# A 5x5 depthwise convolution and a grouped pointwise mix as one product on gathered 2x4-pixel patches

## The edit

The convolution and the mix become one product. Every image is cut into patches of 2x4 pixels, shifted by two columns, so that 8 channels times 8 pixels of a patch are 64 rows; the same 64 rows of the patch to the right (read from DRAM one element further on) fill the other 64 partitions. Eight output channels times the 8 pixels of an output patch are 64 output columns, three blocks of patch rows cover the 5x5 window, and both batches lie in one moving operand of 256 columns. A pair of channel groups fills the two halves of the array's columns. `conv(q)` is a chunk: 4 of a tile's 16 groups, 12 matmuls; 4 chunks make a tile, 24 chunks the whole.

ACT writes a qkv tile by patch into `PATCH`, SP stores it in DRAM (`store_patches`) and gathers it back with 4 DMAs (`take_patches`). The tap windows, 8 shifted 4x44 copies of the zero-padded taps for each channel, are spread through DRAM (`spread_weights`) at the start; ACT waits for that before its first diagonals. POOL places a tile's windows and multiplies them with the pointwise weights (`place_taps`, `mix_taps`). Chunks with q are clipped at 0 by DVE and moved into the q layout by SP (`store_q`, 4 DMAs each), the others are transposed on PE (`conv_by_pixel`). BN's scale is multiplied into `WPR` once. The order of tiles becomes `(2, 4, 0, 3, 5, 1)`, with both batches of a tile in turn (`MADE`), and `after(n, j)` places the steps of attention and the next qkv tiles behind chunks; `LAST` is what follows the last chunk. The projection is added in two parts of two head tiles each.

```diff
-ORDER = (2, 3, 4, 5, 0, 1)
+ORDER = (2, 4, 0, 3, 5, 1)
+MADE = ((0, 0), (1, 0), (0, 1), (1, 1), (2, 0), (2, 1), (3, 0), (3, 1), (4, 0), (4, 1), (5, 0), (5, 1))
+CHUNKS = 4
...
+        def after(n, j):
+            steps = {(0, 1): [("qkv", 4)], (0, 2): [("states", 0)], (0, 3): [("qkv", 5)],
+                     (1, 0): [("states", 1)], (1, 1): [("qkv", 6)], (1, 3): [("qkv", 7)],
+                     (2, 0): [("raw", 6)], (2, 1): [("states", 2), ("qkv", 8)], (2, 2): [("raw", 7), ("states", 3)], (2, 3): [("qkv", 9)],
+                     (3, 0): [("raw", 8)], (3, 1): [("qkv", 10)], (3, 2): [("raw", 9)], (3, 3): [("qkv", 11)],
+                     (4, 0): [("attend", 0), ("attend", 1)], (4, 1): [("attend", 2), ("attend", 3)],
+                     (4, 2): [("attend", 4), ("attend", 5)], (4, 3): [("attend", 6), ("attend", 7), ("states", 4)],
+                     (5, 0): [("project", 0), ("project", 1), ("states", 5)], (5, 1): [("states", 6), ("attend", 8)],
+                     (5, 2): [("project", 2), ("project", 3), ("states", 7)], (5, 3): [("project", 4), ("project", 5)]}
+            return steps.get((n, j), [])
+        LAST = [("attend", 9), ("attend", 10), ("project", 6), ("project", 7), ("attend", 11), ("attend", 12), ("attend", 13),
...
+            def spread_weights():
+                sp.wait_ge(S["ld_taps"], 16 * QT)
+                for t in range(QT):
+                    for c in range(2):
+                        for y in range(2):
+                            sp.dma_start(tap_rows[c, t * P:(t + 1) * P, PATCH_W * y:PATCH_W * y + PATCH_W, :], tapped(t, HD * y + PATCH_W * c)).then_inc(S["st_taps"], 16)
...
+            spread_weights()
...
+            def store_patches(k):
+                sp.wait_ge(S["pad_rd"], 4 * k + 4)
+                sp.dma_start(patch_rows[k, 0:P * 8 * AREA].rearrange("(p m) -> p m", p=P), PATCH[k % 3].rearrange("p y x a b -> p (y x a b)")).then_inc(st_patch[k % 3], 16)
+            def take_patches(k, half):
+                n, b = MADE[k]
+                sp.wait_ge(st_patch[k % 3], 16 * (k // 3 + 1))
-                        sp.dma_start(rep_flat[32 * s:32 * s + 32, n % 2, i], pad_flat[32 * i:32 * i + 32, ORDER[n % QT], s:s + SPAN]).then_inc(ld_rep[n % 2], 16)
+                    sp.wait_ge(S["cv_ps"], CHUNKS * (n - 2) + 2 * half + 2)
+                for c in range(2):
+                    rows = patch_rows[k, c:c + P * 8 * AREA].rearrange("(g r m) -> r g m", g=GROUPS, m=AREA)
+                    sp.dma_start(TAKEN[n % 2][64 * c:64 * c + 64, 8 * half:8 * half + 8, b, :], rows[:, 8 * half:8 * half + 8, :]).then_inc(ld_taken[2 * (n % 2) + half], 16)
...
+            def store_q(q):
+                n, j = divmod(q, CHUNKS)
+                sp.wait_ge(S["cv_rd"], q + 1)
+                for pp in range(2):
+                    rows = slice(GROUPS * (2 * j + pp), GROUPS * (2 * j + pp) + GROUPS)
+                    for b in range(B):
+                        at = (2 * pp + b) * P
+                        sp.dma_start(QR[b][rows, 2 + ORDER[n], :], TMP[q % 3][:, at:at + P]).then_inc(ld_q[q % 3], 16)
+            sp.wait_ge(S["st_taps"], 16 * QT * 4)
...
+            for n in range(QT - 2):
+                k = 2 * n + 4
+                store_patches(k)
+                take_patches(k, 0)
+                load_taps(n + 2)
+                store_patches(k + 1)
+                take_patches(k, 1)
+                take_patches(k + 1, 0)
+                take_patches(k + 1, 1)
+                if n == 1:
+                    for j in range(CHUNKS):
+                        store_q(2 * CHUNKS + j)
+            for j in range(CHUNKS):
+                store_q(5 * CHUNKS + j)
...
+            def mix_taps(h):
+                n, half = divmod(h, 2)
+                t = ORDER[n]
+                shape = [P, 8, HD, HD]
+                pool.wait_ge(S["tap_mv"], 2 * n + 2)
+                pool.wait_ge(S["ld_pw"], 32)
+                if h >= 2:
+                    pool.wait_ge(S["cv_ps"], 2 * (h - 1))
+                for y in range(ROWBLOCKS):
+                    pool.tensor_tensor(WCONV[h % 2][:, :, y], TAPW[:, 8 * half:8 * half + 8, y].rearrange("p g y x -> p g (y x)").unsqueeze(2).broadcast_to(shape),
+                                       PWR[:, GROUPS * t + 8 * half:GROUPS * t + 8 * half + 8, :].unsqueeze(3).broadcast_to(shape), ALU.mult).then_inc(S["wt_rd"], 1)
...
+            def take_qkv(k):
+                n, b = MADE[k]
+                act.wait_ge(S["qkv_ps"], k + 1)
+                if k < 3:
+                    act.wait_ge(S["pad_zero"], 4)
+                    act.wait_ge(st_patch[k % 3], 16 * (k // 3))
+                src = pair(qkv_pair(k)).rearrange("p (a y b x) -> p y x a b", y=2, b=HW // PATCH_W, x=PATCH_W)
+                to = PATCH[k % 3]
+                for y in range(2):
+                    act.activation(to[:, y, 2:4, 1:AROWS - 1, 0:ACOLS - 1], src[:, y, 0:2], ACT.Copy).then_inc(S["pad_rd"], 1)
...
+            def conv(q):
+                n, j = divmod(q, CHUNKS)
+                half = j // 2
+                if j % 2 == 0:
+                    pe.wait_ge(S["wt_rd"], ROWBLOCKS * (2 * n + half + 1))
+                    pe.wait_ge(ld_taken[2 * (n % 2) + half], 64 * (n // 2 + 1))
+                if q >= 2:
+                    pe.wait_ge(S["cv_rd"], q - 1)
+                elif q == 0:
+                    pe.wait_ge(S["wpr_rd"], 1)
+                for pp in range(2):
+                    for y in range(ROWBLOCKS):
+                        for g in range(2):
+                            at = 4 * j + 2 * pp + g
+                            rows = TAKEN[n % 2][:, at, :, :].rearrange("p b (a x) -> p b a x", x=ACOLS)[:, :, y:y + HW // 2, 0:HW // PATCH_W]
+                            w = WCONV[half][:, at % 8, y].rearrange("p o r -> p (o r)")
+                            mm = pe.matmul(bank(1, q % 2)[64 * g:64 * g + 64, 256 * pp:256 * pp + 256], w, rows, start=(y == 0), stop=(y == ROWBLOCKS - 1))
+                mm.then_inc(S["cv_ps"], 1)
...
+            pe.wait_ge(S["inv_rd"], CT)
+            pe.wait_ge(S["pad_rd"], 8)
+            pe.wait_ge(S["raw_rd"], 2)
+            for m in range(CT):
+                mm = pe.matmul(bank(1, 0)[:, m * P:(m + 1) * P], INVB[:, m], IDENT, start=True, stop=True)
+            mm.then_inc(S["inv_ps"], 1)
+            for k in (2, 3):
+                raw_by_pixel(k, 0)
+                raw_by_pixel(k, 1)
+            for n in range(QT):
+                for j in range(CHUNKS):
+                    q = CHUNKS * n + j
+                    conv(q)
+                    if q - 1 in PIXEL_USES:
+                        conv_by_pixel(q - 1)
+                    pe_steps(after(n, j))
+            pe_steps(LAST)
...
+            def take_chunk(q):
+                n = q // CHUNKS
+                dve.wait_ge(S["cv_ps"], q + 1)
...
```

More of the change, by code:

```diff
@@ L193, in mamba_attention_kernel, with tapped @@
         OP_PAIR = ((0, 1), (3, 0))
[L195 to L208 removed]
+        def tapped(t, q):
+            at = taps_at + HD * HD * t + q
+            step = list(wpr_flat.ap[0])
+            return bass.AP(wpr_flat.tensor, at, [step, [1, PATCH_W], [1, WINDOW]])
@@ L842, in act_between, with act_steps @@
+            def act_steps(steps):
+                for what, i in steps:
+                    if what == "qkv":
+                        take_qkv(i)
+                    elif what == "raw":
+                        take_raw(i, 0)
+                        take_raw(i, 1)
                     elif what == "attend":
                         reciprocal(i)
-            act.wait_ge(S["ld_qw"], 32 * SH)
-            for s in range(SH):
-                rows = slice(32 * s, 32 * s + 32)
-                act.activation(DWQ[rows], DWR[rows].rearrange("p t i (r d) -> p (t i) r d", d=5)[:, :, :, s], ACT.Copy).then_inc(S["dwq_rd"], 1)
@@ L877, in _ @@
-            for t in range(2):
-                take_q(0, t)
-            def product(n, i):
-                t, k = ORDER[n % QT], OTHERS[i]
-                done = scalar_products(n) + by_scalar(n).index(i)
-                if done:
-                    m = n if i == by_scalar(n)[1] else n - 1
-                    last = by_scalar(n)[0] if m == n else by_scalar(m)[1]
-                    act.wait_ge(S["pool_add"], pool_adds(m) + last)
-                act.activation(APROD[:, :, :], tap(t, k), ACT.Copy, scale=DW[:, t, k:k + 1]).then_inc(S["act_prod"], 1)
@@ L890, in _ @@
[L890 to L909 removed]
+            take_qkv(0)
@@ new lines, in pe_steps @@
+            def pe_steps(steps):
+                for what, i in steps:
+                    if what == "qkv":
+                        qkv(i)
+                    elif what == "raw":
+                        raw_by_pixel(i, 0)
+                        raw_by_pixel(i, 1)
+                    elif what == "states":
+                        states(i)
+                    elif what == "attend":
+                        attend(i)
+                    else:
```

(10 more changed lines are left out.)

651 lines of the change are left out of this document (291 added, 360 removed).

## The computation

```python
qkv = einsum('bchw,oc->bohw', x, qkv_w)                 # 768 channels
agg = depthwise_conv(qkv, dw_w, 5x5, padding=2)         # each channel on its own
agg = einsum('bgihw,goi->bgohw', agg in groups of 8, pw_w)
t   = concat([qkv, agg]).reshape(B, 64, 24, N)          # 64 heads of q, k, v with 8 channels each
q, k = relu(t[:, :, :8]), relu(t[:, :, 8:16]);  v = concat([t[:, :, 16:], ones])
vk  = einsum('bhdn,bhen->bhde', v, k)
out = einsum('bhde,bhen->bhdn', vk, q);  out = out[:-1] / (out[-1:] + 1e-15)
out = einsum('bchw,oc->bohw', out, proj_w) * inv + shift  # BN, then added to x
```

## Where the time went without the edit

| what | value |
|---|---|
| median of three runs | 795.5 us (794.94 to 800.83) |
| profiled execution | span 797.3 us, from the first to the last instruction; its own total time is not recorded apart |
| busy PE, DVE, POOL, ACT | 699.0, 609.7, 505.9, 432.6 us |
| PE's weight loads, beside its matmuls | 450.2 us |
| first qkv matmul of the stage | 534.05 us |
| last matmul | ends at 793.47 us |

### One profiled run, no edit

The page is one execution under the profiler, slowest core; times in us unless marked ns, Lnnn a source line. Parts: engine busy times, 40 slices in busy tenths (PEclk is TensorE's granted clock), DMA queues, the critical chain, the costliest instruction groups (busy, mean ns, idle before and its releaser), DMA issues.

```text
span 797.3 us, 26003 instructions
## 1 busy us (share of the span) xinstructions
PE 699.0 (88%) x11728; PEld 450.2 (56%) x11728; DVE 609.7 (76%) x465; ACT 432.6 (54%) x772; POOL 505.9 (63%) x200
## 2 busy tenths in 40 slices
PE   2799987999889999999999969887689878788998
PEld 1333334889878988798888843333222353233633
DVE  6598666889889989989998961548999984698422
ACT  1436898988677767877777510234324425453032
POOL 1010456799969988988998861008969967897000
PEclk9999989999999999999999989979999989999999
DMA  6000442400722033142100015006768835886101
GB/s 189 0 1 3 132 133 101 91 18 17 175 70 70 18 99 93 56 121 85 43 18 17 4 40 147 0 1 146 166 137 183 185 69 127 173 190 144 53 1 53
DMA packets 36582, 67.13 MB, mean 84 GB/s; under 512 B 15768, under 2 KB 16792, under 8 KB 36472
## 3 DMA queue, kind: packets, MB, share of 16 engines
q1 hardware_dynamic: 35512, 65.13, 32.8%
q10 hardware_dynamic: 960, 0.35, 0.2%
HBM read 28.95 MB, written 6.42 MB: 44 GB/s over the span
## 4 chain that ended last, share of the span: by engine, by line
PE 68%; DVE 17%; ACT 10%; issue 4%; POOL 1%; DMA 1%; DVEq 0%; SPq 0%; ACTq 0%; POOLq 0%
PE PS L1075 27%; DVE PS L1555 9%; PE PS L1097 7%; PE PS L959 5%; PE PS L1253 5%; PE PS L1186 3%; PE PS L1127 3%; PE PS L931 2%; PE PS L1094 2%; PE PS L1198 2%; PE PS L1209 2%; PE PS L1166 2%; PE PS L939 2%; PE PS L1225 2%; PE PS L1258 2%
## 5 line engine op out<-in xcount | busy, mean ns | idle before, releaser
L484 POOL TENSOR_TENSOR X<-X,spare 128x2048 f32<-128x2048 f32 x32 | 146.7, 4588 | 18.0 <-DVE X L1446 9.3
L1075 PE MATMUL PS<-mid,arena 128*32 128x128 f32 x4096 | 138.4, 275 | 7.1 <-issue 6.3
L1075 PE MATMUL PS<-WPR,arena 128*32 128x128 f32 x2048 | 130.5, 273 | 3.2 <-issue 1.7
L1075 PEld LDWEIGHTS PS<-mid,arena 128*32 128x32 f32 x4096 | 121.9, 111 | 19.8 <-issue 13.0
L1075 PE MATMUL PS<-APROD,arena 128*32 128x128 f32 x2048 | 129.8, 273 | 3.0 <-issue 2.7
L1075 PEld LDWEIGHTS PS<-WPR,arena 128*32 128x32 f32 x2048 | 112.3, 110 | 13.9 <-issue 7.2
L1075 PEld LDWEIGHTS PS<-APROD,arena 128*32 128x32 f32 x2048 | 110.6, 110 | 2.8 <-issue 2.4
L746 ACT ACTIVATE arena<-arena,small 128x512 f32<-128x512 f32 (+1 forms) x150 | 99.5, 712 | 17.4 <-DVE X L1446 9.8
L1555 DVE SCALAR_TENSOR_TENSOR PS<-arena,DW,PS 128x1024 f32<-128x1024 f32 x76 | 97.9, 1289 | 2.4
L484 POOL TENSOR_TENSOR WIN<-WIN,spare 128x2048 f32<-128x2048 f32 x16 | 73.4, 4585 | 11.2 <-DVE WIN L1446 9.3
L484 POOL TENSOR_TENSOR arena<-arena,spare 128x2048 f32<-128x2048 f32 x16 | 73.3, 4582 | 8.5 <-DVE arena L1446 4.5
(11 more groups left out here) (179 smaller groups left out, 1377.2 us busy)
## 6 DMA issues: line engine op xcount, KB each, us to landing
arena<-arena SPq DMA_DIRECT2D x192, 153.0 KB, 3.4
arena<-dt_rows SPq DMA_DIRECT2D x56, 256.0 KB, 4.0
X<-in_x SPq DMA_DIRECT2D x4, 1024.0 KB, 7.2
dt_rows<-arena SPq DMA_DIRECT2D x8, 512.0 KB, 2.6
spare<-c_rows SPq DMA_DIRECT2D x64, 64.0 KB, 2.1
mid<-dt_rows SPq DMA_DIRECT2D x8, 256.0 KB, 3.3
out<-X SPq DMA_DIRECT2D x4, 512.0 KB, 2.6
WIN<-in_win SPq DMA_DIRECT2D x1, 1024.0 KB, 10.2
```

Of the source, the lines that this page charges most:

```text
L484: pool.tensor_tensor(HB[s % 4], HB[s % 4], CROW[:, k % 2:k % 2 + 1, :].broadcast_to([P, QN, HALF]), ALU.mult).then_inc(S["g_rd"], 1)
L1075: mm = pe.matmul(PS[32 * n:32 * n + 32, 4 + i, j * P:(j + 1) * P], DXT[:, DT_ * b + g, 4 * h + j, 32 * i:32 * i + 32], DIAGB[k % 2][n][:, ...
```

## Forecast, written ahead of the run

DVE bounds the first 85 us, PE the last 150. First chunk at 564.5, plus 170.5 of PE work left, 4.8 chunk ends, 6 stalls and 3.8 tail gives 749.6, scaled to 748 us; range 733 to 785.

## On the chip

The kernel now needs 4.3% less time.

The changed kernel takes 761.92 us (median of 4 runs, 760.5 to 765.68) against 798.0 of the kernel before beside it (four runs, 794.94 to 800.83, the three of the prediction among them): ratio 0.9572, 95% interval [0.9523, 0.9622]. Timed again later (e8) it gave 0.9562 [0.9517, 0.9607]. The forecast of 748 was 14 us too low, inside its range. The profiled execution took 762.08 us with a span of 760.3. One of the four executions of e2, the profiled one, was slower than the rest (761.05 us against 749.4 to 753.7), and the ratio of e2 leaves it out.

A forecast was written before the change was run, and what follows sets the result against it.

The forecast's parts named there:

- The bounds before: Kernel before: DVE's taps bound 559.2 to 643.8 us; after that the chain names only PE pieces.
- PE's work, -20.6: PE's sum falls from 208.3 to 187.7 us because the 12 pointwise blocks go, 20.6 us.
- The chunk, 2.65: Each convolution chunk on PE takes 2.65 us if the array's halves run together, 5.3 if one after the other.
- ends of 0.2: Pipe end of about 0.2 us at each of 24 chunks on PE, 4.8 us in all, bounds 0 and 9.6.
- The 753: Total in us if entry and exit of each chunk both pay for draining the array, instead of 748.
- The start: Group norm, qkv 2, ACT copies, store and gather before the first chunk: it begins at 564.5 us, bounds 558 and 575.
- Stalls, 6 (2 to 15): PE waits around states, attention, projections and hand-overs after the first chunk: 6 us, bounds 2 and 15.
- The tail: From the last matmul to the end: 3.8 us, as in the kernel before.
- Costed at nothing: DVE's chunk copies, BN's scale and shift, ACT's short copies and POOL's weights add no time, hidden behind PE's work.
- Rival B: Patch stores and gathers become the bound, 5 us landings not overlapping: 24 us more, 772 us; chance 0.17.
- Rival C: Tap-window stores hold ACT's diagonals at 70 us by up to 19 us (767), middle 757; chance 0.10.
- five signs: Chunk 2.65 us, DVE under half busy from 560, first chunk near 564, PE over 90% busy, stage to 534 unmoved.

The follow-up runs named there:

- e8: The changed kernel run once more, nothing altered: 759.1 us, ratio 0.9562 to the kernel before.
- e2: Changed kernel with SP's queue reordered so the transfers the first chunk needs go first: 749.89 us over three agreeing executions, ratio 0.9477 to the kernel before.
- e7: Kernel before with only 4 taps a tile on DVE, the other 4 to 7 left out: 785.78 us, ratio 0.989.
- e9: Kernel before with 4 taps a tile on DVE, 2 on POOL, none on ACT, 7 of 25 left out: 769.07 us, ratio 0.9686.
- e12: Changed kernel with 6 full-width products a chunk in place of 12 half-width, other weights, same columns: 748.06 us, one run.
- e10: Changed kernel with only the left array half's products, half of the convolved channels left out: 755.68 us, one run.
- e1: Changed kernel with qkv tiles 4 and 5 made ahead of the first chunk: 749.59 us, ratio 0.9462 to the kernel before.
- e6: Changed kernel with the first part's attention and projections moved from between chunks to behind the last chunk: 768.49 us, ratio 0.9693 to the kernel before.
- e4: Changed kernel without storing or gathering patches, convolved values left out: 749.02 us, ratio 0.9452 to the kernel before.
- e5: Changed kernel with each chunk's products ordered one array half after the other: 768.75 us, ratio 0.9685 to the kernel before.
- e3: Changed kernel with qkv 4 and 5 first, SP's transfers reordered, attention 14 and 15 ahead of projections in the last list: 749.69 us, ratio 0.9457.

## Afterwards

### Why the prediction was right and where it was short

**The bounds before.** Right that DVE bounds the first part, incomplete otherwise. POOL was busy 74.4 of the 84.6 us beside DVE and the text did not name it: DVE's relief alone gave 9 us (e7), relief of both 25 us of stage (e9), less PE work 14.5 more. And the chain before holds not "only PE pieces" after 643.8 us: five divisions of some 2.3 us between PE's attention pieces stand in it, the 10.0 us shown at e9. The prediction kept the new order's gain out of its argument; its sum has it nonetheless, since it adds PE's pieces and 6 us of stalls. The 12.7 us for which the pointwise blocks waited for DVE's sums are in the kernel before's own groups:

```profile
L1258 PE MATMUL PS<-arena,PWB 128*32 128x512 f32 x192 | 24.6, 633 | 12.7 <-DVE arena L1555 12.7
```

**PE's work, -20.6.** The pointwise blocks left, but 14.2 us of busy time is what e9 and the changed kernel differ by. The width changes take 7.0 (e12), and 20.6 - 7.0 = 13.6 is near it; the two kernels also ran at different mean clocks (0.99 and 0.96), so the closeness is not a proof.

**The chunk, 2.65 (bounds 2.65 to 5.3), and ends of 0.2.** The choice between the bounds was right, and e10 shows why: the halves run together. The parts were sized a little off: 2.59 for the columns, 0.29 for the two changes of width, 24 x 2.88 = 69.1 us where the prediction has 63.5 + 4.8 = 68.3. I had called the 0.2 "pipe end" and left open whether entry and exit both pay. Both do: 0.15 inside the chunk and 0.15 to 0.2 in the block behind it. With that the trace agrees in kind with the Trainium skill, TensorEngine Tiling (Array Packing), Key Properties, that changing the tiling mode drains the array: it shows a price at every entry and exit, though not what the array does in it. The 753 that the prediction made of that rule took 0.4 a chunk, and 0.29 was measured.

**The start: the step that failed.** First chunk at 564.5 (the terms as written add up to 564.3), measured 572.8. The group norm gave 1.7 (ended 551.7, forecast 550), which lies within the 543.7 to 554.8 of the traces. Qkv 2 and its copies took 7.1 us where 6.7 were allowed. The rest is the patch path, in two different ways. The store was priced 2.6 + 0.5 and took 7.8 (558.87 to 566.70): the price held for an idle queue, where such a store landed in 2.95 us (the first one, issued at 540.84; 2.96 in e2), but here the second tile's gathers were ahead of it, and the DMA share was 0.93 from 558.8 to 572.8 us. e2 takes back 4.8 of it by order alone. The gathers were priced 4.0 + 0.5, as one, and took 6.1: the first landed in 4.4 us, but the chunk needs two of the tile, and the second lands 1.7 us behind the first. e2 leaves that unchanged. The text had the clue to the cure ("the next qkv tiles, which could run and may not"), and e1 prices it: 7.5 us of stage with the cold chunks.

**The cold chunks.** Not forecast. 7.16 for two chunks that take 5.48 warm: 1.7 us. PE had stood still 8 us, over which the clock was 0.59. The prediction charged the idle clock to qkv 2 (5 us for 3.43) and not to the chunk behind the wait, although its own times leave some 4 us of it (qkv 2 and 3 and two raw tiles from 550 on end near 560).

**Stalls, 6 (2 to 15).** From 572.8 to 755.8 us PE was idle 3.4 (1.59 and 1.26 in the first two windows, 0.5 behind DVE in the last list): less than taken. From the first chunk to the last matmul it took 183.0 us, forecast 181.3. That this is so close is partly luck: 2.6 us of stalls too many stand against 0.8 for the chunks, 1.7 for cold ones and 1.8 of other PE time that I can't assign.

**The tail.** 4.5 for 3.8. In sum against the span: 1.7 for the group norm, 6.6 for the rest of the start, 1.7 behind the first chunk and 0.7 for the tail make the 10.7 of 760.3 - 749.6. The other 3.2 us of the 14 lie outside the trace: 748 was scaled down by 1.6 from 749.6, and the median of the changed kernel lies 1.6 above its profiled span. The prediction set a span against times there. In every run listed the time is 1.8 us longer than the span, so the profiled execution before took some 799.1 us (an estimate), 0.45% above the median and not 0.2%; scaled with times, 751.4 us gives 748.0 all the same.

**Costed at nothing.** DVE's copies, BN's scale, ACT's copies and POOL's weights held: behind the first chunk none of them stands on the chain with a piece longer than 1.1 us. e6 shows what covers the last tile's patches: the work between chunks.

**Rival B (the patch path is the bound), 0.17.** Half right: it is at the start, where it costs 8, and nowhere else; e4 leaves 0.5 us for all other tiles, though the DMA share was 0.87 and a gather took 6.0 us to land. The five microseconds that B took per landing were right, its "do not overlap" was wrong: gathers issued together land some 1.7 us apart, near the 1.6 that the forecast gave each.

**Rival C (tap windows hold ACT at 70 us).** Refuted. The stores of 176-byte runs were issued in 20.5 us, near the 19 of the estimate, and ACT's first diagonals came at 69.65 (70.43 before), 23 us after the last of them had landed (46.67). But what paced them was not what the estimate priced: the stores landed 1.06 us apart, at 88 GB/s with a DMA share of 1.33 from 24.0 to 46.6 us, so the transfers set the pace and not their issue. The issues:

```profile
19.55 20.48 SPq L343 DMA_DIRECT2D tap_rows<-WPR  x24
```

**What would show it.** Of the five signs four came: chunks of 24 records at 2.74 us, DVE under half busy, PE over 90% to its last matmul (179.6 of 183.0 us), and no shift from 70 us on (ACT at 69.65 for 70.43, the first qkv product at 535.97 for 534.05). The first chunk at 572.8 is just inside the 575 that I had set as the point of failure.

### What to carry to other kernels

Where a new path of transfers must deliver before the bottleneck engine can start, price each landing with the transfers that are in front of it in the same queue, and put independent work of that engine ahead of its wait: that was worth 7.5 us of stage here, ordering the transfers 4.2, and both together no more than the first (one trace each; the times of e1 and e2 do not tell them apart). Price a block that switches the array's width by what it does to its neighbours as well. Before you credit the relief of a busy engine, look for the next one at its shoulder: DVE's relief alone was worth 9 us, with POOL's 25.

### What the runs showed of the hardware

Two halves of the array with 64 output columns each run fully beside each other: 12 records in one half 2.73 us, 24 in both 2.74 (e10). Even written one half after the other, three products at a time, they overlap in part: 3.23 (e5). A change between half-width and full-width products costs about 0.15 us each way (e12). After a stop of 3.1 to 8.4 us the first two chunks take 7.0 to 7.9 us instead of 5.3 to 5.5 (changed kernel, e2, e6), at a granted clock of 0.50 in their first 2.7 us (changed kernel) or 4 us (e2), though it was 1.00 just before the stop; a stop of 5.5 us between warm chunks did the same (4.99 for 2.74, e6). So a hole of 3 us costs up to 2.6 more than its own length, and one of 1.35 or 1.82 us cost none of this (e1, e3). A store of 648 KB landed in 2.95 us with nothing ahead and in 7.8 behind four gathers. Gathers of 324 KB in runs of 648 bytes landed some 1.7 us apart, stores of 88 KB in runs of 176 bytes 1.06 us apart.
